# Products of the matmul engine that nobody reads, ahead of both expert loops and of the attention

## The edit

TensorE makes products of the float16 identity with a constant table of 512 columns, into bank 0, which nothing reads before it is written again: fourteen ahead of each expert loop, once `gidx` is written, and twelve ahead of the attention, once three tiles of tokens are combined.

```diff
+            def idle_products(count):
+
+                for _ in range(count):
+                    nc.tensor.matmul(bank[0][:, :], ident16, iota4[:, :, :].rearrange("p s k -> p (s k)"), start=True, stop=True)
+
@@ tile_loop
                     pe.wait_ge(bias_rows, 32)
+                pe.wait_ge(s["gidx"], 1)
+                idle_products(14)
                 for j in range(RUN + 3):
                     if j < RUN:
                         gate_up(s, j, expert_of(j))
@@ the order of TensorE's work
             routing(ffn[0], True)
             tile_loop(ffn[0], True)
             pe.wait_ge(attw_in, 32)
+            pe.wait_ge(ffn[0]["combined"], 3)
+            idle_products(12)
             attention(att, ffn[1])
             routing(ffn[1], False)
             tile_loop(ffn[1], False)
```

## What the kernel has to compute

```python
def _L0_attn_ref(X, W_in, b_in, W_out, b_out, gamma, beta):
    Xn = _layernorm(X, gamma, beta)
    Q, K, V = jnp.split(Xn @ W_in + b_in, 3, axis=-1)
    K = _rotary(K, ROT_DIM)
    V = _rotary(V, ROT_DIM)
    A = jnp.sum(_cos_sim(K) * _cos_sim(V), axis=-2)
    A = 0.5 * A + 0.5
    Y = A[:, None, :] * Q
    return Y @ W_out + b_out + X

def _L0_ffn_ref(x, ...):                       # 16 experts, top 4 per token
    logits = x @ router_weight.T + router_bias
    top_val, top_idx = jax.lax.top_k(logits, TOP_K)
    top_val = jax.nn.softmax(top_val, axis=-1)
    ...
    gate_up = jnp.einsum('th,ehd->etd', x, gate_up_proj) + gate_up_proj_bias[:, None, :]
    gate = jnp.minimum(gate_up[..., ::2], LIMIT)
    up = jnp.clip(gate_up[..., 1::2], -LIMIT, LIMIT)
    glu = gate * jax.nn.sigmoid(gate * ALPHA)
    out = jnp.einsum('etd,edh->eth', (up + 1.0) * glu, down_proj) + down_proj_bias[:, None, :]
    return (out * router_scores.T[:, :, None]).sum(axis=0)

x = x + 0.5 * _L0_ffn_ref(_layernorm(x), ...)
x = x + _L0_attn_ref(_layernorm(x), ...)
x = x + 0.5 * _L0_ffn_ref(_layernorm(x), ...)
```

## Where the time went without the edit

| | before |
|---|---|
| time, median of 3 runs | 730.63 us (729.94 to 731.37) |
| profiled execution: its time / its span | 730.58 us / 727.8 us |
| mean granted clock of TensorE | 0.876 |
| TensorE / VectorE / ScalarE / GpSimd busy | 76% / 70% / 46% / 46% |
| first loop: `gidx` written; first product with gathered rows | 104.64 us; 111.17 us, after 7.31 us of idleness |
| second loop: the same | 473.63 us; 480.67 us, after 7.81 us |
| attention: TensorE's last product of the first loop; its first transpose | 318.47 us; 336.79 us, after 18.32 us |
| granted clock from 108 to 110 us, from 334 to 336, from 478 to 480 | 0.50 each |

### Profiler output for the unedited kernel

How to read it: one execution, slowest core, us unless ns; L and a number is a source line. 1 busy time by engine, 2 the same in 40 slices (tenths; PEclk the granted TensorE clock), 3 DMA queues, 4 the chain that set the end, 5 groups by cost and what they waited for, 6 DMA issues and landing times.

```text
span 727.8 us, 12827 instructions
## 1 busy us (share of the span) xinstructions
PE 551.0 (76%) x3302; PEld 351.4 (48%) x3346; DVE 510.7 (70%) x1317; ACT 333.8 (46%) x847; POOL 335.0 (46%) x339
## 2 busy tenths in 40 slices
PE   2945218999999999944897993459999999999600
PEld 2934114566665665522454662226666565665400
DVE  4479985777777776735898955947777777776477
ACT  4424543555555555531573563015555555555400
POOL 1212014777777777630010111047777777777400
PEclk9966557999999999985999896569999999999955
DMA  8951026777676668734312000057667776668378
GB/s 307 416 211 38 1 73 137 150 152 158 152 152 155 152 154 153 152 132 170 117 50 68 29 30 29 1 113 145 153 157 152 153 154 152 154 153 148 92 289 288
DMA packets 117874, 102.64 MB, mean 141 GB/s; under 512 B 92790, under 2 KB 101127, under 8 KB 117808
## 3 DMA queue, kind: packets, MB, share of 16 engines
q1 hardware_dynamic: 98288, 56.04, 28.8%
q0 software_dynamic: 15296, 41.60, 23.9%
q10 hardware_dynamic: 4224, 4.19, 1.7%
HBM read 54.00 MB, written 27.08 MB: 111 GB/s over the span
## 4 chain that ended last, share of the span: by engine, by line
PE 42%; DVE 21%; POOL 14%; DMA 12%; issue 6%; ACT 3%; SPq 1%; DVEq 0%; POOLq 0%; ACTq 0%
PE bank L759 17%; PE bank L780 8%; POOL y_dram L366 8%; POOL work L359 7%; PE bank L838 4%; DVE X L1221 4%; DVE wexp L1006 4%; DMA work<-work 4%; PE bank L747 3%; DMA work<-xn_dram,gidx 3%; DMA work<-y_dram 3%; PE bank L768 2%; PE bank L653 2%; PE bank L644 1%; DVE work L1122 1%
## 5 line engine op out<-in xcount | busy, mean ns | idle before, releaser
L759 PE MATMUL bank<-wexp,work 128*128 x948 | 235.2, 385 | 21.4 <-DMA work<-work 18.3
L359 POOL DMA_INDIRECT work<-xn_dram,gidx x158 | 154.4, 978 | 125.0 <-DVE gidx L1148 68.8
L366 POOL DMA_INDIRECT y_dram<-work,sidx x158 | 158.5, 1003 | 62.0 <-issue 39.0
L1190 DVE TENSOR_SCALAR work<-bank,cols 128x256 f32<-128x256 f32 x158 | 85.9, 543 | 115.4 <-ACT work L504 111.1
L504 ACT ACTIVATE work<-bank,cols 128x256 f32<-128x256 f32 x158 | 74.8, 473 | 178.3 <-ACT cols L511 92.0
L759 PEld LDWEIGHTS bank<-wexp,work 128*128 128x128 f16 x948 | 93.3, 98 | 105.0 <-issue 23.0
L780 PE MATMUL bank<-wexp,work 128*128 x948 | 131.3, 274 | 4.7 <-DVE work L1203 4.7
L780 PEld LDWEIGHTS bank<-wexp,work 128*128 128x128 f16 x948 | 81.3, 97 | 30.0 <-issue 7.4
L352 POOL TENSOR_TENSOR xs<-xn,xs 128x1024 f16<-128x1024 f32 x8 | 17.0, 2124 | 158.8 <-ACT xs L428 158.8
L747 PE MATMUL bank<-biases,pick 128*128 128x256 bf16 (+1 forms) x276 | 88.8, 322 | 0.0
L527 ACT ACTIVATE work<-bank,cols 128x256 f32<-128x256 f32 x158 | 74.9, 474 | 23.5 <-PE bank L780 8.1
(11 more groups left out here) (159 smaller groups left out, 545.3 us busy)
## 6 DMA issues: line engine op xcount, KB each, us to landing
work<-y_dram SPq DMA_DIRECT2D x22, 512.0 KB, 4.1
wexp<-in_w_exp SPq DMA_DIRECT2D x14, 768.0 KB, 16.9
yc<-y_dram SPq DMA_DIRECT2D x10, 512.0 KB, 4.6
xn_dram<-xs ACTq DMA_DIRECT2D x8, 512.0 KB, 3.0
work<-xn_dram,gidx POOLq DMA_INDIRECT x158
work<-work SPq DMA_TRANSPOSE x158
y_dram<-work,sidx POOLq DMA_INDIRECT x158
X<-in_x SPq DMA_DIRECT2D x4, 512.0 KB, 6.9
```

The lines of the kernel that those rows point to most:

```text
L359: nc.gpsimd.indirect_dma_start(out=xg[:, j % UNROLL, :], out_offset=None, in_=xn_dram, in_offset=bass.IndirectOffsetOnAxis(ap=gidx[:, j:j ...
L366: nc.gpsimd.indirect_dma_start(out=y_dram, out_offset=bass.IndirectOffsetOnAxis(ap=sidx[:, j:j + 1], axis=0), in_=yb[:, j % UNROLL, :], in ...
L759: mm = nc.tensor.matmul(acc, xT[u][:, x, c, :], expert(w, e, c * GU, GU), start=False, stop=(c == C - 1 and (x, w) == PARTS[-1]))
L1190: V.tensor_scalar(up[:, b], gu[:, HID:GU], col(T_ULIM), col(T_UNLIM), ALU.min, ALU.max).then_inc(s["up"], 1)
```

## Forecast, written ahead of the run

TensorE was taken to set the pace of both expert loops, starting at half clock. Gains of 2.4 (first loop), 2.3 (second) and 2.4 (attention) make 7.1, less about 0.6: 6.5 us, hence 724.1 us, range 722.2 to 727.0.

## Timing with the edit

Faster: a run takes 0.65% less time than it did.

| | before | after |
|---|---|---|
| time, median of 5 runs each | 730.93 us (729.94 to 732.63) | 725.49 us (724.38 to 727.28) |
| ratio, 95% interval | | 0.9935 (0.9908 to 0.9962) |
| profiled execution: its time / its span | 730.58 / 727.8 us | 724.60 / 722.8 us |
| mean granted clock of TensorE | 0.876 | 0.888 |

The kernel is faster by 5.4 us by the medians, 4.7 us (2.8 to 6.7) by the ratio.

A forecast was written before the change was run, and what follows sets the result against it.

The forecast's parts named there:

- the clock: Both loops and attention: 512-column products raise TensorE's half-speed clock within 4.7 to 5.6 us of their start.
- The products cost nothing in the loops: Both loops: fourteen products fill 5.9 us of the 6.5 or 7.0 between row indices and first rows.
- 1.2 us late: Attention: twelve products end at about 338.0, 1.2 us after the transposes could begin; full-clock transposes win back 1.0.
- the 1.4 that were forecast at most: Loops: a gap under 1.4 us is left; after the first loop the clock held for about 3 us of idleness.
- the lengths of the low stretches: Low stretches of 5.6 (first loop), 4.7 (second) and 5.5 us (attention) lose half: 2.8, 2.3 and 2.7 us.
- its own terms, 2.7 - 1.2 + 1.0: Attention: key products save 2.7 us, transposes start 1.2 late and win back 1.0; net stated as 2.4.
- GpSimd in the second loop: Loops: GpSimd starts its scatters from tile 0's result, so it moves forward too; second loop's gain 2.3 us.
- 7.1 us: Sum of the gains in first loop, second loop and attention: 2.4 + 2.3 + 2.4, before later waits.
- A small term that was not there: Later waits for rows take back about 0.6 us of the 7.1 us sum.
- The losing side: The chip does not raise the clock; attention's transposes start 1.2 us late, about 732 us; chance of slower 0.04.

## Looking back

### Why the prediction was right, and where it was not

The forecast was 724.1 us (722.2 to 727.0); the kernel took 725.49, and its gain was 4.7 us (2.8 to 6.7) by the ratio, 4.2 (2.3 to 6.1) when measured again, where the forecast said 6.5.

**The cause was as forecast: the clock.** TensorE began each expert loop and the attention at 1.2 GHz, after idle or light work (18.32 us of idleness ahead of the attention; 7.31 and 7.81 us ahead of the loops, with the clock at 0.50 already). With products that nobody reads in that idle time, the granted clock rose to 2.4 GHz before the real work in the profiled execution, and the first six products of the first loop took 1.30 us start to start, where they had taken 2.54. With the same products and waits but 4 columns instead of 512, TensorE was busy for 0.51 us instead of 5.78, the clock was still at 0.50 when the rows came, and the kernel took 729.21 us against 729.99 before: a gain of 0.7 us by the ratio (-1.5 to 2.8), not clear of zero. So the clock is the main cause of the measured gain; that the waits themselves have a small share in it is not excluded.

**The products cost nothing in the loops, as forecast.** They were to fit between the row indices and the first rows. In the profiled execution they ended at 111.17 us (first loop), and the rows came at 111.33; in the second loop 1.64 us were left over, a little more than the 1.4 that were forecast at most, and the clock stayed at 1.00 over that gap. In the attention they were to be 1.2 us late; they were about 1.1 us late, and transposes in 1.04 us instead of 1.94 made up most of it, as forecast.

**The step that failed: the lengths of the low stretches.** The prediction took 5.6 us (first loop), 4.7 (second loop) and 5.5 (attention) as the time that TensorE works before its clock rises, from the one profiled execution, and halved each. In that pair of traces the first and the last came out: from before to after, the first loop's start shortened by 2.65 us (forecast 2.4) and the attention's by 2.45 (forecast 2.4, though its own terms, 2.7 - 1.2 + 1.0, make 2.5). A loop's start is here the time from the row indices to GpSimd's first scatter, the attention's that from its first group normalised to VectorE's first rotation of keys. But the stretch differs from one execution to the next. In four traces without products ahead of the first loop it took 5.6, 4.9, 2.9 and 3.0 us from the first real product, 4.1 on average; in five without products ahead of the attention 5.5, 2.8, 2.8, 4.7 and 3.0 from the first key product, 3.8 on average. These two happened to be profiled at their slow end. Over eight traces the products shortened the first loop's start by 1.5 us and the attention's by 1.4, not 2.4 each. Ahead of the second loop the stretch was 4.7, 5.7, 5.8 and 3.8 us, 5.0 on average: there the forecast's 4.7 was not too long, and the shortfall has another cause.

**A second step that failed: GpSimd in the second loop.** The start of the second loop shortened by 1.5 us over the eight traces, where 2.3 was forecast. The prediction said that GpSimd's scatters start from tile 0's result and move forward with it. In the first loop they did: in three of its four starts with products the first scatter came 15.2 to 15.4 us after the row indices, against 16.4 to 18.1 without. (In the fourth the rows came late, and TensorE waited 1.96 us for them.) In the second loop, in both traces of the whole change, the first scatter did not wait for TensorE. It stood right behind the gather of tile 8, which had waited 3.14 and 3.49 us for the transposed rows of tile 4. In the first of them tile 0's result was ready at 484.41 us and was scattered at 485.95, in the second at 481.38 and 483.56; against a scatter that waits for nothing else, that is about 1.2 and 1.9 us late. In the two other kernels with products there nothing was lost, and the first scatter came 15.75 and 15.05 us after the row indices, against 17.6 on average without. Without the two late scatters the second loop's gain would have been about 2.3 us, an estimate from these numbers, and that is what was forecast.

**What the three starts add up to.** 1.5, 1.4 and 1.5 us make 4.4 us, not 7.1, and 4.4 lies inside both measured intervals. It rests on single traces of each kernel and leans on that of the kernel before, which has the longest start in all three places; without it the sum is 3.6.

**Why a start that is earlier stays earlier.** From the first scatter at 122.70 us to 305.8 GpSimd, in the trace of before, gathers and scatters in turns and never stands idle for more than 0.4 us, and after the change it is the same from 120.22 to 303.5. TensorE is as full there: 48.98 of 50 us from 120 to 170, 49.64 from 170 to 220. So the body of the loop begins with the first scatter and moves with it. The prediction took TensorE as the engine that sets its pace and GpSimd as nearly as full; which of the two does was not separated.

**A small term that was not there.** The 0.6 us that later waits for rows were to take back did not show over the eight traces; that the forecast took them off its 7.1 brought it nearer to the result, by luck. In the profiled execution the second loop's body was 1.05 us longer than before, but over eight traces it took 197.2 us on average with and without products ahead of it, and the first loop's 196.3 both ways.

**The losing side.** That the clock would not rise on such products, with 732 us, did not occur. In eleven starts with products the clock rose 2.9 to 5.6 us after they began, in ten of them before the products ended. In the eleventh, ahead of the attention in the second trace of the whole change, it rose 0.5 us after their end: twelve products were just too few there, and the transposes took 1.29 us instead of 1.04.

**What stays open.** With the attention's products alone the gain was 4.5 us (2.8 to 6.2), and its start shortened by only 1.4 on average (2.5 between the traces of before and after). Yet leaving them out of the whole change cost nothing measurable (725.39 us without, 725.20 with). The stretch from the second group's rotation to the second routing took 101.9 to 106.0 us, with no order by the products ahead of it. In it the clock falls and rises several times, so chance there may hide or feign a gain of this size; this was not tested by itself. Whether the attention's set adds anything to the whole change is not shown by the times.

### What to carry to other kernels

Where TensorE waits several microseconds for data at the start of a pipelined stage, products without a reader in that wait can raise its clock before the data come. Here 4.6 to 5.8 us of such products did it in ten of eleven places, and with 0.5 us the clock was still low when the rows came. They should end about when the data arrive: in the attention they ended 1.1 us late, of which transposes at the full clock won back 0.9. Don't price the gain from one trace: take the low stretch from several, and ask which other engine or transfer will release the pipeline once TensorE is early.

### What the hardware showed that was not expected

Ahead of the two expert loops, the time that TensorE had been working before its clock rose varied between 2.9 and 5.8 us, for real and for unread products alike, in kernels that did the same work there. The clock also falls while TensorE is nearly always busy. Windows of the kernel after, in the attention, TensorE's timeline around the first of them, and a window of the kernel before around the same products:

```profile
400.00:405.00 5.00, 4.77 (x21) 4.27 (x22) 5.00 (x10) 2.35 (x5) 2.12 (x1) 0.58 0.01 3
425.00:430.00 5.00, 4.74 (x29) 4.10 (x29) 0.16 (x1) 2.71 (x6) 2.13 (x1) 0.81 0.14 49
...
400.00:401.00 1.00, 0.77 (x6) 0.77 (x7) 1.00 (x5) 1.00 (x2) 0.16 (x1) 0.91 0.00 0
401.00:402.00 1.00, 1.00 (x6) 1.00 (x6) 1.00 (x1) 1.00 (x4) 1.00 (x1) 0.50 0.00 0
```

```profile
394.70 3.60 PE L856 MATMUL bank<-xnT,win 128*128 128x512 f32 x8
398.13 1.84 PE L814 MATMUL bank<-rkv,work 128*128 128x1 f32 x16
400.23 3.10 PE L658 MATMUL bank<-pw,xnT 128*128 128x16 f32 x16 [0.26 <-DVE amix L1281]
```

```profile
377.00:382.00 5.00, 4.74 (x38) 4.33 (x37) 4.96 (x12) 4.68 (x10) 1.83 (x1) 1.00 0.49 166
```

TensorE is busy for 4.77 of 5 us, at a mean granted clock of 0.58. Before the clock fell, at about 400.8 us, it had made sixteen of a single column (1.84 us), and it was at sixteen of 16 columns. In this kernel the clock also fell at about 376.9 us, and in the kernel with unread products of 4 columns at 378.8 and 402.7, each time within or right behind the sixteen of 16 columns. It is not so each time: in the kernel before, the same products between 377 and 382 us left the clock at 1.00, and from 425 to 430 us it was 0.81 in the kernel after and 1.00 in the kernel with products of 4 columns, with TensorE busy for 4.74 and 4.75 us. What makes the clock fall there was not tested.
